# Last expert layer of a four-level perceiver kernel: other ranks, squares on another engine, another order of evictions

### What does this kernel compute?

```
num = einsum('bsd,ed->bse', inputs, waff)
aff = num / (norm(inputs) * norm(waff) + 1e-9)
router_probs = softmax(aff)
cap = clip(floor(S * sigmoid(aff.mean() - threshold)), 4, S)     # S = 512; the sequences here have 64 tokens
tcr = one_hot(argmax(router_probs), E)
order = argsort(-aff, axis=1); ranks = argsort(order, axis=1)
dispatch = tcr * (ranks < cap)
for each expert e: out += gelu((inputs * dispatch[e]) @ W1[e] + b1[e]) @ W2[e] + b2[e]
```

### What was edited?

In the router: the affinity weights' squares are formed before the last additions of layer 1's expert layer, summed by PE and copied by DVE there, and POOL takes their root at layer 6. ACT squares the tokens with an accumulated sum ahead of its half of the transposed copy. XNL moves from POOL to DVE. Ranks are found for the token's own expert only: PE transposes RP and ROH (8 rows of 512), ACT copies both, and for each sequence one matmul of the one-hot rows with the score rows gives 64 columns, all scores of the sequence in each token's own expert; DVE compares them with its own score (RMI). In the blocks: the cast of the odd group comes after the next block's `gathered_tokens`, and the overflow fetches start after e = 5.

```diff
+        RAT, ROT = (wv(at, TOK, rows=slice(0, 8)) for at in (5184, 5696))
+        RGT, REQ, RMP = wv(6208, NT, 64), wv(6464, NT, 64), wv(6720, NT, 8)
+        RMI, RKM, RSQ, RWF = wv(6752, NT), wv(6756, NT), wv(6208, NT, D), wv(11000, 16)
...
@@ POOL @@
+                if l == 6:
+                    pool.wait_ge(L2f_norms2, 1)
+                    POOL.tensor_tensor(C("w_norm"), C("w_norm"), C("half"), ALU.pow).then_inc(L2f_norms, 1)
...
                     pool.wait_ge(L2f_norms2, 2)
                     POOL.tensor_tensor(RA, RA, C("half")[:, 0:NT], ALU.pow).then_inc(L2f_norms, 1)
-                    POOL.tensor_tensor(RS1, RS1, C("half")[:, 0:8], ALU.pow).then_inc(L2f_norms, 1)
-                    pool.wait_ge(L2f_xnh, 1)
-                    POOL.tensor_tensor(XNL, xn[:, :, :], XNH, ALU.subtract).then_inc(L2f_xnl, 1)
...
-                        if e >= 6:
-                            fetch_expert(e - 6)
-                    fetch_expert(2)
+                        if e >= 5:
+                            fetch_expert(e - 5)
                     fetch_expert(3)
@@ ACT @@
             self1(0)
+            for i in range(NT):
+                act.wait_ge(ln_xn, 4 * LN[8] + i + 1)
+                ins = ACTE.activation(RSQ[:, i, :], xn[:, i, :], ACT.Square, accum_out=RA[:, i:i + 1])
+            ins.then_inc(L2f_norms2, 1)
             layernorm(8)
...
+            act.wait_ge(rk_spread, 5)
+            ACTE.copy(RAT, bank(4, TOK, rows=slice(0, 8))).then_inc(rk_turned, 1)
+            act.wait_ge(rk_spread, 6)
+            ACTE.copy(ROT, bank(5, TOK, rows=slice(0, 8))).then_inc(rk_turned, 1)
...
                 if 1 <= b <= 8:
+                    split_high(1, 2 * b - 1)
                     spread_high(1, 2 * b - 2)
...
                 result_high(b)
-                if b < 8:
-                    split_high(1, 2 * b + 1)
@@ DVE @@
+            DVE.tensor_tensor(RWF, C("L2f_waff"), C("L2f_waff"), ALU.mult).then_inc(L2f_sums, 1)
             add_x(5, (4, 5, 6, 7))
+            dve.wait_ge(L2f_summed, 1)
+            DVE.tensor_copy(C("w_norm"), bank(3, 8)).then_inc(L2f_norms2, 1)
             layernorm(6)
...
-            for i in range(NT):
-                link(DVE.tensor_tensor(sq, xn[:, i, :], xn[:, i, :], ALU.mult))
-                link(DVE.tensor_reduce(RA[:, i:i + 1], sq, X, ALU.add))
-            wf2 = wv(5696, 16)
-            DVE.tensor_tensor(wf2, C("L2f_waff"), C("L2f_waff"), ALU.mult).then_inc(L2f_sums, 1)
-            dve.wait_ge(L2f_summed, 1)
-            DVE.tensor_copy(RS1, bank(3, 8)).then_inc(L2f_norms2, 2)
             dve.wait_ge(L2f_norms, 2)
             for i in range(NT):
-                ins = DVE.tensor_scalar(RT[:, i, :], RS1, RA[:, i:i + 1], 1e-9, ALU.mult, ALU.add)
+                ins = DVE.tensor_scalar(RT[:, i, :], C("w_norm"), RA[:, i:i + 1], 1e-9, ALU.mult, ALU.add)
...
             first_hot(ROH, RL, RA, RT, RB_, "rev8", 8)
+            DVE.tensor_tensor(RMP, ROH, RP, ALU.mult).then_inc(rk_diag, 1)
+            dve.wait_ge(rk_diag, 5)
+            DVE.tensor_reduce(RMI, RMP, X, ALU.add)
...
-            ranks(1)
-            link(DVE.tensor_scalar(RK, RK, 1.0, RC_[:, 2:3], ALU.add, ALU.is_le))
-            link(DVE.tensor_tensor(ROH, ROH, RK, ALU.mult))
+            dve.wait_ge(L2f_xnh, 1)
+            DVE.tensor_tensor(XNL, xn[:, :, :], XNH, ALU.subtract).then_inc(L2f_xnl, 1)
+            dve.wait_ge(rk_spread, 7)
+            other = bank(6, NT, 64)
+            mine = RMI.unsqueeze(2).to_broadcast([128, NT, 64])
+            DVE.tensor_tensor(RGT, other, mine, ALU.is_gt)
+            link(DVE.tensor_tensor(REQ, other, mine, ALU.is_equal))
+            link(DVE.tensor_tensor(REQ, REQ, C("before").unsqueeze(1).to_broadcast([128, NT, 64]), ALU.mult))
+            link(DVE.tensor_tensor(RGT, RGT, REQ, ALU.add))
+            link(DVE.tensor_reduce(RKM, RGT, X, ALU.add))
+            link(DVE.tensor_scalar(RKM, RKM, 1.0, RC_[:, 2:3], ALU.add, ALU.is_le))
+            link(DVE.tensor_tensor(ROH, ROH, bc8(RKM), ALU.mult))
@@ PE @@
+            pe.wait_ge(L2f_sums, 1)
+            for c in range(2):
+                ins = mm(bank(3, 8), C("ones"), RWF[:, 8 * c:8 * c + 8], c == 0, c == 1)
+            ins.then_inc(L2f_summed, 1)
             layernorm(6, spare=2)
...
             mm(bank(3, 2, at=8), C("ones"), RB_[:, 0:2]).then_inc(L2f_summed, 1)
-            pe.wait_ge(L2f_mean, 1)
-            spread_scores(1)
+            for i in range(NT):
+                ins = PE.transpose(bank(4, 128, rows=slice(0, 8), at=128 * i), RP[:, i, :], ident)
+            ins.then_inc(rk_spread, 1)
+            pe.wait_ge(rk_diag, 5)
+            for i in range(NT):
+                ins = PE.transpose(bank(5, 128, rows=slice(0, 8), at=128 * i), ROH[:, i, :], ident)
+            ins.then_inc(rk_spread, 1)
+            pe.wait_ge(rk_turned, 2)
+            for i in range(NT):
+                for par in range(2):
+                    at = slice(128 * i + 64 * par, 128 * i + 64 * par + 64)
+                    ins = mm(ps[half(par), 6, 64 * i:64 * i + 64], ROT[:, at], RAT[:, at])
+            ins.then_inc(rk_spread, 1)
```

More of the change, by code:

```diff
@@ L59 @@
     ("bcausal", 128), ("bfull", 128), ("before", 64), ("slot32", 32), ("slot16", 16), ("rev8", 8),
-    ("rev16", 16), ("nhalf", 4), ("half", 8), ("Lx_bo", 256),
+    ("rev16", 16), ("nhalf", 4), ("half", 8), ("w_norm", 8), ("Lx_bo", 256),
     ("iota", 128), ("tri128", 128), ("low8", 64), ("k128", 4), ("k128z", 4), ("pw", 2),
@@ L119, in build @@
         comb_T, comb_Ts, gathered, rk_diag = sem("comb_T"), sem("comb_Ts"), sem("gathered"), sem("rk_diag")
-        rk_spread, router_d = sem("rk_spread"), sem("router_d")
+        rk_spread, router_d, rk_turned = sem("rk_spread"), sem("router_d"), sem("rk_turned")
         router_exp, router_logits = sem("router_exp"), sem("router_logits")
@@ L1391, in _ @@
             bc8 = lambda a: a.unsqueeze(2).to_broadcast([128, NT, 8])
-            sq = wv(5184, D)
-            for i in range(NT):
-                link(DVE.tensor_tensor(sq, xn[:, i, :], xn[:, i, :], ALU.mult))
-                link(DVE.tensor_reduce(RA[:, i:i + 1], sq, X, ALU.add))
-            wf2 = wv(5696, 16)
-            DVE.tensor_tensor(wf2, C("L2f_waff"), C("L2f_waff"), ALU.mult).then_inc(L2f_sums, 1)
-            dve.wait_ge(L2f_summed, 1)
-            DVE.tensor_copy(RS1, bank(3, 8)).then_inc(L2f_norms2, 2)
             dve.wait_ge(L2f_norms, 2)
             for i in range(NT):
-                ins = DVE.tensor_scalar(RT[:, i, :], RS1, RA[:, i:i + 1], 1e-9, ALU.mult, ALU.add)
+                ins = DVE.tensor_scalar(RT[:, i, :], C("w_norm"), RA[:, i:i + 1], 1e-9, ALU.mult, ALU.add)
             link(ins)
@@ L2438, in packed @@
     c["half"] = np.full((128, 8), 0.5)
+    c["w_norm"] = np.zeros((128, 8))
     c = {n: np.asarray(a, np.float32) for n, a in c.items()}
```

### Where does the old version spend its time?

How to read it: one execution, slowest core, us unless ns; L and a number is a source line. 1 busy time by engine, 2 the same in 40 slices (tenths; PEclk the granted TensorE clock), 3 DMA queues, 4 the chain that set the end, 5 groups by cost and what they waited for, 6 DMA issues and landing times.

```text
span 1561.2 us, 22623 instructions
## 1 busy us (share of the span) xinstructions
PE 1388.5 (89%) x9148; PEld 910.0 (58%) x9148; DVE 951.8 (61%) x1742; ACT 599.6 (38%) x850; POOL 55.2 (4%) x68
## 2 busy tenths in 40 slices
PE   5988889899999999888888999999998488786997
PEld 3555478356665657665574665666575278772544
DVE  5556621588888885244526988888833667614434
ACT  4512021366666664121115666666621045431202
POOL 0000000100000000000010000000000112310000
PEclk9998999999999999998879999999998589997977
DMA  5210126067766667300222667677762036460000
GB/s 197 104 55 1 54 108 243 23 213 214 215 215 213 216 215 252 134 1 1 85 81 83 219 212 216 216 216 216 216 250 101 1 125 221 148 235 0 1 0 14
DMA packets 106071, 215.85 MB, mean 138 GB/s; under 512 B 10864, under 2 KB 76528, under 8 KB 98544
## 3 DMA queue, kind: packets, MB, share of 16 engines
q1 hardware_dynamic: 104816, 206.02, 40.7%
q0 software_dynamic: 1152, 8.39, 1.5%
HBM read 146.74 MB, written 67.63 MB: 137 GB/s over the span
## 4 chain that ended last, share of the span: by engine, by line
PE 71%; DVE 16%; DMA 5%; issue 5%; ACT 2%; POOL 1%; SPq 1%; POOLq 0%; DVEq 0%; ACTq 0%
PE ps L237 29%; PE ps L1690 4%; PE ps L1703 3%; PE ps L1691 3%; PE ps L1692 3%; PE ps L1670 3%; PE ps L1704 3%; PE ps L1671 3%; PE ps L1673 3%; PE ps L1672 3%; PE ps L1676 2%; PE ps L1654 2%; PE ps L1724 2%; PE ps L1718 2%; PE ps L1634 2%
## 5 line engine op out<-in xcount | busy, mean ns | idle before, releaser
L607 ACT ACTIVATE wk<-ps,wk 128x1024 f32<-128x1024 f32 x128 | 142.8, 1116 | 188.0 <-DVE wk L946 188.0
L946 DVE TENSOR_REDUCE wk<-ps 128x1 f32<-128x1024 f32 x128 | 155.7, 1216 | 84.7 <-PE ps L1676 84.7
L616 ACT ACTIVATE wk<-wk 128x1024 f16<-128x1024 f32 x128 | 185.2, 1447 | 54.8 <-DVE wk L953 52.8
L959 DVE SCALAR_TENSOR_TENSOR wk<-wk 128x1024 f16<-128x1024 f32 x128 | 179.5, 1403 | 0.0
L237 PE MATMUL ps<-wk,ring 128*128 128x128 f32 (+3 forms) x896 | 135.3, 315 | 29.6 <-issue 11.7
L964 DVE STREAM_TRANSPOSE wk<-wk 128x1024 f32<-128x1024 f32 x128 | 156.9, 1226 | 0.1
L237 PEld LDWEIGHTS ps<-wk,ring 128*128 128x128 f32 x896 | 120.1, 213 | 43.4 <-issue 25.2
L237 PE MATMUL ps<-ring,wk 128*128 128x256 f32 (+2 forms) x456 | 112.0, 400 | 4.8 <-DVE wk L1152 1.7
L237 PE MATMUL ps<-wk 16*64 16x64 f32 (+8 forms) x1172 | 90.3, 242 | 15.6 <-ACT wk L725 8.1
L1670 PE MATMUL ps<-ctx_T,ring 128*128 128x512 f16 x256 | 97.3, 380 | 3.6 <-DVE ring L942 3.0
L237 PEld LDWEIGHTS ps<-ring,wk 128*128 128x128 f32 (+2 forms) x456 | 85.2, 201 | 24.3 <-issue 7.3
(11 more groups left out here) (328 smaller groups left out, 2182.5 us busy)
## 6 DMA issues: line engine op xcount, KB each, us to landing
blocks<-wk SPq DMA_DIRECT2D x512, 128.0 KB, 3.5
ring<-blocks SPq DMA_DIRECT2D x40, 1024.0 KB, 5.4
ring<-units SPq DMA_DIRECT2D x34, 1024.0 KB, 6.5
xn_both<-blocks SPq DMA_DIRECT2D x22, 1024.0 KB, 5.5
ring<-experts SPq DMA_DIRECT2D x16, 1024.0 KB, 6.9
ring<-context SPq DMA_DIRECT2D x16, 384.0 KB, 3.8
wk<-context SPq DMA_DIRECT2D x16, 384.0 KB, 3.2
wk<-blocks SPq DMA_DIRECT2D x2, 1024.0 KB, 5.0
```

The source lines that it names most:

```text
L607: ACTE.activation(blocks, bank(2 * (t % 2), 2, 4, 128), ACT.Exp, bias=WNM[:, t % 4:t % 4 + 1], accum_out=WRS[:, t % 4:t % 4 + 1]).then_inc ...
L616: ACTE.activation(weight_halves(t)[0], WXP[:, t % 2, :], ACT.Identity, scale=WRI[:, t % 4:t % 4 + 1]).then_inc(xa_PH, 1)
L946: DVE.tensor_reduce(WNM[:, t % 4:t % 4 + 1], bank(2 * (t % 2), 1024), X, ALU.max, negate=True).then_inc(xa_max, 1)
L959: DVE.scalar_tensor_tensor(low, WXP[:, t % 2, :], WRI[:, t % 4:t % 4 + 1], high, ALU.mult, ALU.subtract).then_inc(xa_PL, 1)
```

### What were the times without the change?

| | |
|---|---|
| median of 3 runs | 1567.45 us |
| the runs | 1571.95, 1558.79, 1567.45 |
| the profiled execution | 1563.0 us |
| its span | 1561.2 us |
| granted PE clock, mean of the span | 0.936 |
| busy PE, DVE, ACT, POOL | 1388.5, 951.8, 599.6, 55.2 us |

### What did the forecast say?

Bound by DVE's serial chain in the router, then by engines handing over in the expert blocks. Gains of 21.9 + 3.0 + 13.3 - 0.15 = 38 us, from 1565.3, gave 1527 us, range 1515 to 1542.

### What happened to the run time?

The kernel now needs 2.8% less time.

The changed kernel took 1525.15 us (median of four executions, 1514.21 to 1528.98); the kernel before, beside it, 1569.65. The ratio is 0.9718 (95% interval 0.9649 to 0.9788): 2.1 to 3.5% faster. The profiled execution took 1523.36 us (span 1521.5, before 1561.2).

What follows compares the result with a forecast made beforehand.

Steps and rivals of the forecast that it cites:

- What bounds it: a chain, then a loop: Router: no engine full, bound by DVE's serial chain; expert blocks: a loop in which engines hand over.
- Norms, 6.5: Router: with squares on ACT and one POOL power, RP comes 6.5 us earlier, 4.8 to 7.0 by the ends.
- Ranks: Router, RP to counting matmuls: new rank matmuls take 1.86 us, XNL 1.64; whole router gains 21.9 us.
- Bias matmuls late next, by 0.15: Router, PE: bias matmuls behind the rank matmuls end at 1225.95, 0.15 us after DVE's chain, and start the counting matmuls.
- Blocks at 12.27, not 10.66: Expert blocks: moved cast shortens each from 12.50 to 12.27 us, set by DVE's circle, not PE's 10.66; 3.0 us together.
- Rival 2: Blocks: the wait for the eviction is the bound, not DVE's circle; blocks fall to 10.66, total 1517 us; chance 0.08.
- signs of being wrong: DVE waiting over 2 us for rank matmuls, blocks near 10.7 or over 12.5, a POOL fetch wait, or half clock.
- Fetches, 13.3: Blocks: overflow weights fetched one block earlier remove two PE waits and the half clock behind, gaining 13.3 us.
- Rival 1: Blocks: fetches stay late, by slot, last landing or shared DMA engines; 13.3 us not gained, total 1540; chance 0.12.
- Rival 3, the clock: Blocks: PE loses its clock through three short waits in each; slower, up to 1599 us; chance 0.03.
- Rival 4: Router and fetches: engine hops cost as much as the ranks did, fetches late; gain under 15.7, about 1553; chance 0.04.
- Weights' norms, 0.15: End of layer 1's expert layer: the moved norms add one small copy to DVE's chain, 0.15 us lost.

Runs made afterwards that it cites:

- the later fetch: Changed kernel with the first three overflow fetches issued about half a block later: blocks 140.88 us (143.41 in the changed kernel), profiled 1551.70 us.
- the split fetch: Changed kernel with a new order of VectorE's block work and each expert's overflow fetch cut in two, half a block apart: blocks 132.07 us, median 1529.53 us.

### Why was the prediction right?

The forecast was 1527.0, the range 1515 to 1542; measured, 1525.15. The stages had 38 us forecast and 36.3 measured; the medians differ by 44.5, and what goes beyond the stages lies in other code, which scatters by more. That the total came within 2 us is luck, then; the stages are what was forecast, the router 1.5 better and the blocks 3.4 worse. Point by point:

- *What bounds it: a chain, then a loop.* Right. The router gave what came off DVE's chain, and undoing one part of it at a time gives that part back (1.94 for the squares, 16.4 to 17.6 for the ranks).
- *Norms, 6.5.* Measured 6.95 (RP 4.45 after the copy, 11.40 before). The squares delayed ACT's copy by 0.15 (1215.13 against 1214.98), not 0.5: a square takes a step of 0.40 with its accumulator read beside it, not 0.55. That the logits cover the other branch holds, with 2.08 to spare.
- *Ranks.* Router 23.4 for 21.9. The rank matmuls took 1.12, not 1.86, at a granted clock of 0.50: doubling the earlier row for the half clock was too much (that row's own clock was 0.90 and not 1.00 as the step has it). XNL took 1.22, not 1.64. *Bias matmuls late next, by 0.15*: right in place, DVE done at 1229.34 and the counting matmuls at 1229.48.
- *Blocks at 12.27, not 10.66.* Measured 12.25. The cast's own part was 0.24 a block; with DVE's waits filled the same work goes at 10.99 to 11.36. Rival 2 falls. One of the signs of being wrong came all the same, two blocks over 12.5 (14.46 and 13.72), by the term missed in the next point.
- *Fetches, 13.3.* Here a term was missed, though both stalls went. The step reads that the first fetch "lands some 6 us after the issue (1346.34 to 1352.26), and has 12": I asked if the fetch comes in time, and not whom it delays. SP issues a context load 1.4 to 1.7 us behind the second fetch of an expert; it lands 0.2 to 0.3 us behind that fetch, and DVE waited 2.05 and 1.20. Without these 3.25 the blocks are 140.2, where the forecast's 3.0 + 13.3 gave 140.0. Rival 1 named the sharing, but laid the delay on the fetch; the later and the split fetch show that it is the load that waits, with landings of 5.8 and 4.1 at most for 7.8.
- *Rival 3, the clock.* Falls: 1.00 over five blocks, with pauses of 0.72, 0.35 and 0.21 in each. The Trainium skill (TensorE: Matmul & The Clock Gate, "A second HAM failure mode: psum-queue depth-cycling") warns of such pauses; no run here shows it, and the one block that the prediction counts for it stood behind a single pause of 1.84. In the blocks, after the first up, ups partly at half clock came only behind a wait of 1.84 or more, and not behind each.
- *Rival 4.* Falls: a hop among the ranks costs 0.03 to 0.06 (ACT's copy ends at 1224.67, PE starts at 1224.73), where I took 0.1.
- *Weights' norms, 0.15.* Too small to be seen beside the scatter; not tested.

### What carries over to other kernels?

Price a cut in a serial chain at what is late next, and look for that in the same table: here the logits, then the bias matmuls. When a prefetch is moved earlier, ask which load of another queue will be issued behind it, and issue it in pieces between such loads. An idle wait on the busiest engine (1.84 a block here) is worth only what the next circle allows (0.23).

### What did the runs show that was not expected?

- Two fetches of 1 MB issued 1.6 us apart stretched the landing of a 384 KB load behind them from 3.3 us (median) to 7.8 in the changed kernel and 9.1 with the squares on DVE; with the same two half a block apart it was 4.1 at most. In every kernel with the two together the late load, issued 1.4 to 2.5 us behind the second fetch, landed 0.15 to 0.81 us after it; what holds it there is not shown. In the kernel before the most was already 7.6, at a load for which nobody waited.
- Matmuls on 8 rows were cheap at half clock: 16 records in 1.12 us, where 16 on 128 rows took 3.58.
- Unchanged code scatters by 33 us: the copy of the router's transposes came between 1206.85 and 1240.40. In layer 5 the granted clock of one stretch was 0.94 in one kernel and 0.56 in another (windows of the changed kernel, then of the later fetch).

```profile
790.00:850.00 60.00, 51.92 (x273) 33.63 (x273) 25.32 (x45) 16.50 (x22) 5.52 (x6) 0.94 0.19 62
```

```profile
790.00:850.00 60.00, 54.30 (x231) 48.20 (x232) 11.00 (x26) 4.03 (x7) 5.52 (x6) 0.56 0.15 53
```

TensorE had waited 2.02 and 2.18 us for DVE just before, and ran clock-keeping matmuls ahead of that in both. Why the clock fell in one and not in the other stays open.
